# Feature attention, last layer: numerators and sums in one product, sums exchanged by rows, maxima turned in a bank of their own

### What does this kernel compute?

```python
def _L3_xattn_ref(q, k, v):            # q: x (32, 64, 256); k = v: ctx_2048 (32, 64, 256)
    h = 8
    qh = q.reshape(b * h, d // h, m)    # (256, 8, 256): heads of 8 tokens
    kh = k.reshape(b * h, d // h, -1)
    vh = v.reshape(b * h, c // h, -1)
    qk = jnp.einsum('bdm,bdn->bmn', qh, kh) * scale
    sm = jax.nn.softmax(qk, axis=-1)
    ret = jnp.einsum('bmn,bcn->bcm', sm, vh)
    return ret.reshape(b, c, m)
x = _layernorm(x + _L3_xattn_ref(x, ctx_2048, ctx_2048))
```

### What does the change do?

One product now gives numerators and sums. In `vz` the columns of the two heads of the other half hold ones instead of zeros, and the attends of the two halves go to two separate halves of `pO` (256 columns each). In the half of heads 0 and 1, rows 0 to 15 of each quad then hold numerators and rows 16 to 31 hold sums, in the other half it is the other way round. An attend has 4 products instead of 8, and there are two for each part, one per head b.

The sums lie in the wrong rows. `trade_sums` moves them: two products with a fixed exchange matrix (16 partitions up or down within each 32) on the evicted `both_of` give the sums of all heads in their rows, in `pD`. The eviction is a copy of 512 columns and a second read of 256 columns scaled by a mask `own`; `join` on DVE adds the other half's numerators, masked. The reciprocals read `pD` in PSUM. The division moves behind `add_neg`.

The maxima of four heads are turned in one product for each chunk: `mx` has 32 columns for each quad, one of them used for each head, and the product is 128 by 128 by 128, two instead of 32. All four `add_neg` read the same `pM` and select with `row_of`. `pM` and `pD` share a bank of their own, so the first `first` of a tile no longer waits for `add_neg`. In `both` the wait for `second` now stands behind the first `first`. `parts` runs over chunks inside halves. Constants: `trade` (128 KB) for `sum_of` (64 KB), and `own` in addition; nine more memsets at the start on POOL.

```diff
...
     with Stage(nc, tag, G.owed) as st:
-        sum_of, row_of, minus = st.sb("sum_of", [P, GR, 32]), st.sb("row_of", [P, GR]), st.sb("minus", [P, P])
+        trade, row_of, minus = st.sb("trade", [P, 2, P]), st.sb("row_of", [P, GR]), st.sb("minus", [P, P])
+        own = st.sb("own", [P, 2])
...
-        mx = st.sb("mx", [P, KC, GR, GR])
+        mx = st.sb("mx", [P, KC, GR, 32])
...
-        oE, dE = st.sb("oE", [P, D]), st.sb("dE", [P, D])
-        rec, o = st.sb("rec", [P, D]), [st.sb(f"o{u}", [P, D]) for u in range(2)]
+        both_of, own_of = st.sb("both_of", [P, 2 * D]), st.sb("own_of", [P, D])
+        num, rec, o = st.sb("num", [P, D]), st.sb("rec", [P, D]), [st.sb(f"o{u}", [P, D]) for u in range(2)]
         pX, pS = st.ps("pX", [P, 2, BLK]), st.ps("pS", [P, GR, BLK])
-        pO, pD = st.ps("pO", [P, BLK]), st.ps("pD", [P, BLK])
-        pM = pX[:, :, :].rearrange("p a b -> p (a b)")
+        pO, pMD = st.ps("pO", [P, 2 * D]), st.ps("pMD", [P, 2 * D])
+        pM, pD = pMD[:, 0:D], pMD[:, D:2 * D]
...
-        parts = [(c, half) for c in range(KC) for half in range(2)]
+        parts = [(c, half) for half in range(2) for c in range(KC)]
...
-                for to, src in ((sum_of[:, :, :], d["x3_sum_of"]), (row_of[:, :], d["x3_row_of"])):
+                for to, src in ((trade[:, :, :], d["x3_trade"]), (row_of[:, :], d["x3_row_of"]), (own[:, :], d["x3_own"])):
...
+                pool.memset(mx[:, :, :, :], 0.0).then_inc(z["zeroed"], 1)
                 for u in range(2):
-                    last = pool.memset(vz[u][:, :, :], 0.0)
+                    pool.memset(vz[u][:, :, :], 0.0).then_inc(z["zeroed"], 1)
+                pool.wait_ge(z["zeroed"], 3)
+                for u in range(2):
+                    for c in range(KC):
+                        at_group = vz[u][:, c, :].rearrange("p (g q) -> p g q", q=GR * WIDE)
+                        for at in (2 * HD, 8 * HD):
+                            last = pool.memset(at_group[:, :, at:at + 2 * WIDE].rearrange("p g (j q) -> p g j q", q=WIDE)[:, :, :, 0:HD], 1.0)
...
                 def evict(t):
-                    act.wait_ge(z["attended"], (t + 1) * 2 * QUADS)
+                    act.wait_ge(z["attended"], (t + 1) * QUADS)
                     if t:
-                        act.wait_ge(z["o_ready"], t)
-                    act.copy(oE[:, :], pO[:, 0:D])
-                    act.copy(dE[:, :], pD[:, 0:D]).then_inc(z["evicted"], 1)
-
+                        act.wait_ge(z["joined"], t)
+                    act.copy(both_of[:, :], pO[:, :])
+                    act.mul(own_of[:, :], pO[:, 0:D], own[:, 0:1]).then_inc(z["evicted"], 1)
...
-                        dve.tensor_reduce(mx[:, c, 2 * pair + b, 2 * half:2 * half + 2],
+                        at = 16 - 16 * half
+                        dve.tensor_reduce(mx[:, c, 2 * pair + b, at:at + 16].rearrange("p (j e) -> p j e", e=HD)[:, :, 0],
                                           pX[:, b, :].rearrange("p (j n) -> p j n", j=2), AX.X, ALU.max).then_inc(z["maxed"], 1)
...
                     for j in range(GR):
-                        dve.scalar_tensor_tensor(xneg[t % 2][:, j, :], pM[:, j * D:(j + 1) * D], row_of[:, j:j + 1],
+                        dve.scalar_tensor_tensor(xneg[t % 2][:, j, :], pM, row_of[:, j:j + 1],
                                                  G.x_tok[:, t, :], ALU.mult, ALU.add).then_inc(z["neg_added"], 1)
 
+                def join(t):
+                    dve.wait_ge(z["evicted"], t + 1)
+                    if t:
+                        dve.wait_ge(z["o_ready"], t)
+                    dve.scalar_tensor_tensor(num[:, :], both_of[:, D:2 * D], own[:, 1:2], own_of[:, :], ALU.mult, ALU.add).then_inc(z["joined"], 1)
+
                 def invert(t, part):
-                    dve.wait_ge(z["evicted"], t + 1)
+                    dve.wait_ge(z["traded"], t + 1)
                     at = slice(part * D // 2, (part + 1) * D // 2)
-                    dve.reciprocal(rec[:, at], dE[:, at]).then_inc(z["inverted"], 1)
+                    dve.reciprocal(rec[:, at], pD[:, at]).then_inc(z["inverted"], 1)
 
                 def divide(t):
+                    dve.wait_ge(z["joined"], t + 1)
                     dve.wait_ge(z["inverted"], 2 * (t + 1))
                     if t >= 2:
                         dve.wait_ge(z["y_added"], t - 1)
-                    dve.tensor_tensor(o[t % 2][:, :], oE[:, :], rec[:, :], ALU.mult).then_inc(z["o_ready"], 1)
+                    dve.tensor_tensor(o[t % 2][:, :], num[:, :], rec[:, :], ALU.mult).then_inc(z["o_ready"], 1)
...
                     for i in range(UNITS):
                         if t < TILES - 1:
                             maximum(t + 1, i)
-                        if t and i in (4, 5):
-                            invert(t - 1, i - 4)
-                        if t and i == 6:
-                            divide(t - 1)
+                        if t and i == 4:
+                            join(t - 1)
+                        if t and i in (5, 6):
+                            invert(t - 1, i - 5)
                     if t < TILES - 1:
                         add_neg(t + 1)
+                    if t:
+                        divide(t - 1)
+                join(TILES - 1)
                 for part in range(2):
                     invert(TILES - 1, part)
                 divide(TILES - 1)
...
                 def ready_first(t, i, b):
                     if i == 0:
                         pe.wait_ge(k_here[t % DEEP], 16 * (t // DEEP + 1))
-                        if t:
-                            pe.wait_ge(z["neg_added"], GR * (t - 1) + 2 * (b + 1))
...
                 def both(t, k, side):
                     g = (2, 3) if side == 0 else (0, 1)
                     more = t < TILES - 1
-                    ready_second(t, k, side)
                     if more:
                         first(t + 1, 2 * k + side, 0)
+                    ready_second(t, k, side)
                     second(t, k, g[0], 0)
                     second(t, k, g[1], 0)
                     second(t, k, g[0], 1)
...
                 def turn_maxima(t):
                     pe.wait_ge(z["maxed"], 2 * (t + 1) * UNITS)
-                    for j in range(GR):
-                        for c in range(KC):
-                            for g in range(GR):
-                                last = pe.matmul(pM[quad[g], j * D + c * P:j * D + (c + 1) * P],
-                                                 mx[:, c, g, j:j + 1].to_broadcast([P, 32]), minus[:, :], start=True, stop=True)
+                    if t >= 2:
+                        pe.wait_ge(z["inverted"], 2 * (t - 1))
+                    for c in range(KC):
+                        last = pe.matmul(pM[:, c * P:(c + 1) * P], mx[:, c, :, :].rearrange("p g e -> p (g e)"), minus[:, :],
+                                         start=True, stop=True)
                     last.then_inc(z["m_turned"], 1)
 
-                def attend(t, k, out):
+                def attend(t, k, b):
                     c, half = parts[k]
                     pe.wait_ge(z["exped"], 2 * (t * QUADS + k + 1))
-                    if k == 0 and out is pO:
+                    if k == 0 and b == 0:
                         pe.wait_ge(z["v_ready"], (t + 1) * KC)
                         if t:
                             pe.wait_ge(z["evicted"], t)
-                    for b in range(2):
-                        j = 2 * half + b
-                        for g in range(GR):
-                            lhsT = sum_of[:, j, :] if out is pD else vz[t % 2][:, c, g * GR * WIDE + j * 32:g * GR * WIDE + j * 32 + 32]
-                            last = pe.matmul(out[quad[g], 0:D], lhsT, prob[k][:, g, b, :],
-                                             start=(k == 0 and b == 0), stop=(k == QUADS - 1 and b == 1))
-                    last.then_inc(z["attended"], 1)
+                    j = 2 * half + b
+                    for g in range(GR):
+                        at = g * GR * WIDE + j * 32
+                        last = pe.matmul(pO[quad[g], half * D:(half + 1) * D], vz[t % 2][:, c, at:at + 32], prob[k][:, g, b, :],
+                                         start=(c == 0 and b == 0), stop=(c == KC - 1 and b == 1))
+                    if b:
+                        last.then_inc(z["attended"], 1)
+
+                def trade_sums(t):
+                    pe.wait_ge(z["evicted"], t + 1)
+                    if t:
+                        pe.wait_ge(z["inverted"], 2 * t)
+                    for half in range(2):
+                        last = pe.matmul(pD, trade[:, half, :], both_of[:, half * D:(half + 1) * D], start=(half == 0), stop=(half == 1))
+                    last.then_inc(z["traded"], 1)
...
                         due = {0: None, 1: (t - 1, 3) if t else None, 2: (t, 0), 3: (t, 1)}[k]
                         both(t, k, 0)
                         if due:
-                            attend(*due, pO)
```

(18 more changed lines are left out.)

18 lines of the change are left out of this document (9 added, 9 removed).

### What does the profiler show before the change?

The page is one execution under the profiler, slowest core; times in us unless marked ns, Lnnn a source line. Parts: engine busy times, 40 slices in busy tenths (PEclk is TensorE's granted clock), DMA queues, the critical chain, the costliest instruction groups (busy, mean ns, idle before and its releaser), DMA issues. The chain is left out here.

```text
span 5437.1 us, 83864 instructions
## 1 busy us (share of the span) xinstructions
PE 4926.6 (91%) x33656; PEld 3229.1 (59%) x33656; DVE 3136.7 (58%) x5643; ACT 2016.4 (37%) x2748; POOL 861.6 (16%) x1240
## 2 busy tenths in 40 slices
PE   8359998699999999998988999996999998899899
PEld 5135554466666666666556777775555554555555
DVE  7862224788888888874534666666322225666433
ACT  3211111565566566553224545543111111333311
POOL 3210000253443534432200000000000001100000
PEclk7569998799999999998789999997999998799899
DMA  2114442122212122121100000000344441000143
GB/s 62 29 43 126 126 126 82 47 54 56 54 50 63 42 59 54 47 53 32 39 21 19 18 10 10 18 1 14 117 128 128 126 126 42 29 25 29 39 130 119
DMA packets 386062, 324.99 MB, mean 60 GB/s; under 512 B 238643, under 2 KB 281273, under 8 KB 384623
## 3 DMA queue, kind: packets, MB, share of 16 engines
q1 hardware_dynamic: 385678, 319.64, 20.3%
HBM read 284.54 MB, written 30.63 MB: 58 GB/s over the span
## 5 line engine op out<-in xcount | busy, mean ns | idle before, releaser
L673 DVE TENSOR_TENSOR f_act_g<-f_act_g,f_pu 128x512 f32<-128x512 f32 x288 | 197.9, 687 | 1036.3 <-ACT f_act_g L607 1036.3
L607 ACT ACTIVATE f_act_g<-f_pg 128x512 f32<-128x512 f32 x288 | 171.8, 597 | 1289.7 <-PE f_pu L555 1289.7
L2970 DVE SCALAR_TENSOR_TENSOR g_y<-a_f,a_cw,g_y 128x504 f32<-128x504 f32 x714 | 490.3, 728 | 215.2 <-ACT g_y L2831 209.9
L572 PE MATMUL f_py<-f_w_out,f_hidden 128*128 128x256 f32 x2304 | 550.1, 382 | 18.9 <-DVE f_hidden L678 18.9
L572 PEld LDWEIGHTS f_py<-f_w_out,f_hidden 128*128 128x128 f32 x2304 | 440.5, 191 | 201.6 <-issue 155.8
L555 PE MATMUL f_pg<-g_xT,f_w_in 128*128 128x512 f32 x1152 | 549.0, 599 | 0.0
L555 PE MATMUL f_pu<-g_xT,f_w_in 128*128 128x512 f32 x1152 | 543.1, 594 | 0.0
L3133 PE MATMUL a_f<-g_xT,a_w 128*128 128x512 f32 x952 | 447.8, 614 | 22.5 <-DVE g_y L2970 16.8
L555 PEld LDWEIGHTS f_pu<-g_xT,f_w_in 128*128 128x128 f32 x1152 | 220.0, 191 | 277.9 <-issue 277.9
L3133 PEld LDWEIGHTS a_f<-g_xT,a_w 128*128 128x128 f32 x952 | 181.0, 196 | 234.6 <-issue 224.7
L555 PEld LDWEIGHTS f_pg<-g_xT,f_w_in 128*128 128x128 f32 x1152 | 221.3, 193 | 156.9 <-issue 142.2
(11 more groups left out here) (500 smaller groups left out, 8890.1 us busy)
## 6 DMA issues: line engine op xcount, KB each, us to landing
f_w_in<-in_f_in_w SPq DMA_DIRECT2D x288, 256.0 KB, 2.9
f_w_out<-in_f_out_w SPq DMA_DIRECT2D x288, 128.0 KB, 2.0
f_scale<-f_comb SPq DMA_DIRECT2D x280, 128.0 KB, 3.0
f_scale<-f_comb SPq DMA_DIRECT2D x76, 256.0 KB, 3.3
a_c_row<-c_rows SPq DMA_DIRECT2D x128, 128.0 KB, 3.0
a_w<-in_a_w SPq DMA_DIRECT2D x16, 512.0 KB, 3.9
n_blocks<-a_N SPq DMA_DIRECT2D x256, 32.0 KB, 1.7
a_Nd<-n_blocks SPq DMA_DIRECT2D x64, 128.0 KB, 2.2
```

Source lines behind the costliest of these rows:

```text
L572: last = pe.matmul(py[b % 2][:, t, :], hidden[u][:, t * P:(t + 1) * P], w_out[v][:, :], start=(j == 0 and t % 2 == 0), stop=(j == FT - 1), ...
L673: dve.tensor_tensor(act_g[u][:, :], act_g[u][:, :], pu[u][:, :], ALU.mult).then_inc(gated, 1)
L2970: last = dve.scalar_tensor_tensor(out, v3(front(n, j)[:, :], SEQ)[:, :, 0:SEQ - back_by], cw[(n // NBLK) % 2][:, j, TAPS - 1 - back_by:TAP ...
```

### How fast was the old version?

| | us |
|---|---|
| three runs | 5437.58, 5441.25, 5456.38 |
| median | 5441.25 |
| span of the profiled execution, first to last instruction | 5437.1 |
| PE busy | 4926.6 (91%) |
| DVE busy | 3136.7 (58%) |
| ACT busy | 2016.4 (37%) |
| POOL busy | 861.6 (16%) |

### What was expected?

PE was taken to set the pace, jointly with waits on DVE's maxima. Start +0.8, first tile -4.0, fourteen periods -30.5 (21.74 to 19.56 each) and last tile -2.6 sum to -36.3: 5405 us, range 5390 to 5424.

### Faster or slower?

Faster: a run takes 0.64% less time than it did.

The changed kernel takes 5406.7 us in the median of four runs (5391.39 to 5417.24), the kernel before 5440.3 beside it (four runs). The ratio is 0.9936, 95% interval 0.9916 to 0.9955: faster by 34 us, forecast 36. The profiled execution of after took 5411.55, with a span of 5409.6.

A forecast was written before the change was run, and what follows sets the result against it.

The forecast's parts named there:

- Rule (a): Loop of first products and their maxima on DVE: no half-step is shorter than 1.96, whatever PE has to do.
- F: Start of a half-step: two first products and four second products, then, in most half-steps, an attend.
- Rule (b): Second first product waits for the previous half-step's second maximum; attend follows, at 3.55 less that half-step's length, minimum 1.08.
- Rule (c): An attend takes 1.00 from its first load to the next half-step's start; halved, taken as 0.57.
- the fourth rival: Cheaper than thought: shape changes hide, attend costs 0.50, reciprocals nothing, fewer clock falls; 0.7 a tile, 5395; chance 0.14.
- The exchange: New in the fifth half-step: two products moving the sums, 0.86 plus 0.14 for load and shape change, 1.00.
- The eviction: Two ACT reads, 512 and 256 columns, some 0.95 together; would just fit before the fifth half-step's attend, cost taken 0.
- h0: First of a tile's eight half-steps, h0 to h7, without an attend; forecast 2.08, with 0.1 more from subtractions and division.
- The turning: Tile's end: 4 full-width instructions in place of 64, 0.62; last half-step 4.12 in place of 6.11.
- The ends: Outside the fourteen periods: start +0.8, first tile -4.0, last tile -2.6 us.
- Clock: PE's falls to the 1.2 GHz level in the fourteen periods: three before, the same 5.8 us kept.
- The first rival: Halved attends thin PE's work and the 1.2 GHz level comes more often; at worst 73 more, 5478; chance 0.06.

The follow-up runs named there:

- half maxima: The changed kernel with each maximum taken over 128 of the 256 columns; one time only, 5360.48 us.
- The new turning alone: The kernel before with only the new turning, and the wait for `second` behind the first `first`; ratio to before 0.9963.
- the old turning in the changed kernel: The changed kernel with the 64 narrow instructions put back, into the bank of the first products; ratio to before 0.9960.
- split exchange: The changed kernel with the two products of the sums' exchange moved to the first and second half-steps of the tile behind the next; ratio to before 0.9913.
- filler in h0: The changed kernel with two products that nothing reads added in each tile's first half-step; ratio to before 0.9915.
- filler at the tile's end: The changed kernel with two pairs of unread products, behind the last half-step's products and ahead of the turning of the maxima; ratio to before 0.9951.
- the attends in front of the turning: The changed kernel with the exchange moved whole to the first half-step two tiles on, and the third attend pair moved ahead of the turning; ratio to before 0.9898.

### Why was the prediction right, point by point?

**Rule (a)**, no half-step under 1.96: the cause is right, as the half maxima show, but the floor is 1.90 to 1.91. It binds more than before: PE's loads of first products wait for the maxima at the F's of h1, h2 and h6 (1.14, 1.01 and 0.67 in the rows above). The 0.05 less gains nothing, since by rule (b) the half-step behind is as much longer: h1 and h2 make 4.12 together, and h5 and h6 too, as forecast. The new turning alone and the old turning in the changed kernel have the same floor; they share with after the wait for `second` behind the first `first` and the wider `mx`, and no run takes these apart.

**Rule (b)**, attend at F + 3.55 less the half-step before: h2's attend starts 1.65 behind F (4887.91 to 4889.56; the rule gives 1.65), h3's 1.34 (1.33), h4's 1.64 (1.64), and h5's at the minimum, 1.08. It carried over from the old kernel to the new one and to the split exchange wherever the pair of maxima ends 2.45 behind F. Where the pair ends later the attend is later too: in h7 it comes at 1.43 for 1.34, since the reciprocal had held back the maxima of h6, but there the turning waits for h7's own maxima and nothing is lost. The reciprocals cost nothing, as taken.

**Rule (c)**, the halved attend: taken 0.57, measured 0.57 (4889.56 to 4890.13). The plain half, 0.50, on which the fourth rival stood, was wrong.

**The exchange**: taken 1.00, measured 1.06 in its place and 1.06 taken out. The streaming is 0.86 of it, four instructions at 0.216; the exposed load and the switch of the array's shape share the other 0.20. A drain as named in the Trainium skill ("TensorEngine Tiling (Array Packing)", Tiling Modes, Key Properties) can cost no more than this 0.20 here, and no run separates it from the load.

**The eviction**: ended 0.08 ahead of the point at which it would have held PE. "It just fits" was right: the two reads took 0.95 together (4892.54 to 4893.49), as taken, though the second alone took 0.49, not the 0.37 of a plain copy of the same width, and they began a little earlier than reckoned, 2.41 behind h3's F. A margin of 0.08 is less than the working could tell, so it was luck that it did not cost.

**h0** is the one half-step that I got wrong by more than 0.11: 2.08 forecast, 1.91 measured. I let the division delay the first maximum by 0.1 and kept the old F to F. The division ends at 4885.19 and the maximum starts at 4885.26, F + 1.16, just when it would have started anyway. The subtractions had started 0.75 behind the turning, not 0.87.

**The turning**: h7 4.12 forecast, 4.15 measured, and turning to F 1.64 against 1.62. The period's 0.08 is then h0 (0.17 less), the exchange (0.06 more) and this (0.03 more).

**The ends.** First tile -4.60 (forecast -4.0), start to the first turning +1.1 (+0.8): PE's first product came 5.10 behind the stage's first issue, waiting for the new constant `own`, where it had come at 4.01, waiting for `row_of`.

```profile
4715.32 2.08 PE L2159 MATMUL x_pX<-x_kone,g_x_tok 32*128 32x512 f32 x4 [6.40 <-DMA x_own<-in_x_own]
```

Last tile -0.50 (forecast -2.6): here a fall of the clock met the tail, at 0.85 in the row from 5040.82. The second run of the same kernel, by stretch, had none there:

```profile
5054.57:5076.42 21.85, 16.69 (x172) 9.25 (x172) 7.35 (x13) 9.88 (x13) 1.45 (x2) 1.00 0.00 1
```

21.85 against 24.97 is -3.1. So the work gave 0.5 more than forecast, and the fall of the clock took 2.6 back.

**Sum.** Stage 406.4 to 370.1 is -36.3, which is the forecast sum to the tenth. That is partly chance: the periods gave 32.4 for 30.5 (0.08 each, and one fall less), the last tile 2.1 less than forecast. The span fell by 27.5 only, since in this execution the stage began 6.8 us later than in that of before, and 2.0 more went after it, none of it in lines that the change touches; the medians, 33.6 apart, lie between.

**Signs.** h7, h4 and the pairs of half-steps came out as the prediction asked. Two signs did not: half-steps of 1.90, under 1.96, see rule (a); and PE, which was to be busy near 16 in a period, is busy 18.01 of 19.48. The prediction shows no working for the 16, and the time that the change freed is read from F to F, not from the busy share.

**Clock.** I kept three falls and 5.8 us; there were two, 2.52 each. The first rival, that halved attends bring the 1.2 GHz level more often, did not come true here. What I argued from, that a fall follows the stretch without attends, the runs bear out. Every fall inside a period began in the third half-step. Filling PE's rest in h0 left no fall, where the same kernel had two in both of its profiles; filling it at the tile's end did not help. And in the table the kernels in which PE rests for 0.66 to 0.76 ahead of h1 have one to three falls, those with 0.39 or no rest there have none. The page "TensorE: Matmul & The Clock Gate" of the Trainium skill (A second HAM failure mode) names, for another kernel, small idles between groups of products as the cause; the filler in h0 agrees (0.66 of rest, two falls; filled, none), the one at the tile's end shows that not every idle counts. It is not proved: the filler in h0 has one profile, and at the same rest of 0.66 the number of falls varies (one without the exchange, two in after, three with the filler at the tile's end). Why a rest of 0.76 in h1, which the attends in front of the turning left, brought none stays open.

### What carries over to other kernels?

Write down, from one tile of the trace, the rule by which each step waits, and apply the rules to the new lengths: here three rules gave eight half-steps to 0.17 and the period to 0.08. Halving a product gives half only where the product sets the pace; the loop behind it takes the rest, and here an added step of 1.06 took back half of what was left. Before placing an added step, ask of each slot which wait stands ahead of it: h0 hid 0.73 of 1.06, h1, which also had no attend, hid far less.

### What was not expected of the hardware?

With two products that nothing reads, 0.5 us in a rest of 0.66, the granted clock stayed at 1.00 through fourteen periods, where without them two had fallen to 0.50 for 6.83 us, at a cost of 2.52 each. Two such pairs at the tile's end did not help. Falls can outweigh a longer period: fourteen of 21.00 without a fall took less than fourteen of 20.58 with three.

ScalarE's read of 256 columns of PSUM with a scale by a column took 0.49, a plain copy of 256 columns 0.37. One issue at the start of the stage held the queue of SyncE for 1.31 in after, where the others took 0.33 to 0.44: that of `own`, two values on each of 128 partitions. But the shape of `own` is not the reason: in the kernel without the exchange its issue took 0.43 and the one behind it 0.93. What lengthens one of them stays open. The row of after, then those of the kernel without the exchange:

```profile
4711.55 1.31 SPq L2028 DMA_DIRECT2D x_own<-in_x_own  x1
```

```profile
4720.97 0.43 SPq L2028 DMA_DIRECT2D x_own<-in_x_own  x1
4721.44 0.93 SPq L2024 DMA_DIRECT2D x_kone<-in_x_kone  x1
```
